# Graph attention: messages in three bfloat16 parts, queries as float32 products

### Which function is being tuned?

```python
Qh = (x @ Wq.T + bq).reshape(n, H, D); Kh = ...; Vh = ...      # n = 12500, H = 4, D = 16
Ee = (edge_attr @ We.T + be).reshape(-1, H, D)
score = (Kh[src] * Qh[dst] * (1.0 / np.sqrt(D)) * Ee).sum(-1)
score = jnp.exp(jnp.clip(score, -5.0, 5.0))
msg = Vh[src] * score[..., None]
wV = jax.ops.segment_sum(msg, dst, num_segments=n)
```

### What was edited?

Each message is split during the attention into three bfloat16 parts: ScalarE copies the high part, VectorE subtracts it, ScalarE copies the middle part, VectorE subtracts that into the low part. The sum of messages is then five bfloat16 products with 192 columns, two groups behind instead of one, and VectorE adds the three parts with a reduction before it adds them to the nodes. Queries stay float32, so layer two no longer splits them on GpSimd, and a group's queries are five float32 products instead of fifteen bfloat16 ones; the zeroing product before them is gone. ScalarE's square reads the edges in the strided order and the Relu works in place, in float32. GpSimd's waits for queries stand at nine gathers of a ring's 125, each with a hold behind it, instead of at twelve groups.

```diff
+LEAD = QUERIES + 2
+QUERIED = 2
+PAUSES = 9
...
+        pauses = [i * RING * K // PAUSES for i in range(PAUSES)]
...
-                            if phase == 2 and at and at % 2 == 0:
-                                pool.wait_ge(p.query, T * RING + (at - 1))
...
                             for k in range(K):
+                                if phase == 2 and at * K + k in pauses:
+                                    pool.wait_ge(p.query, T * RING + (at + QUERIED))
+                                    hold(pool)
                                 row_gather(into[:, at % SLOTS, k, 0:width], src_ids[:, at, k:k + 1], p.got[at % SLOTS])
...
             for c in range(CHUNKS):
                 scale(c, d_two)
-                if c > 0:
-                    split_queries(c - 1)
-            split_queries(CHUNKS - 1)
...
                 for k in range(K):
-                    for s in range(SPLIT):
-                        mm = nc.tensor.matmul(to[:, k * D:(k + 1) * D], turned[:, k, :], block_rows[:, s * D:(s + 1) * D],
-                                              start=False, stop=False)
+                    mm = nc.tensor.matmul(to[:, k * D:(k + 1) * D], turned[:, k, :], block_rows, start=False, stop=False)
...
-                nc.tensor.matmul(ps_query[u][:, 0:K * D], ones16[:], zeros16[:], start=True, stop=False)
...
-                        of = (u - 1) % SLOTS
-                        pe.wait_ge(p.message, g + SLOTS)
-                        sum_messages(ps_node[(u + QUERIES) % SLOTS], hot32[:, of], message[:, of])
+                        of = (u - 2) % SLOTS
+                        pe.wait_ge(p.parted, g + 1)
+                        queries_follow = not (last and u + QUERIES >= SLOTS)
+                        sum_messages(ps_node[(u + QUERIES) % SLOTS], hot[:, of], message_parts[:, of], last=not queries_follow)
...
-                nc.scalar.activation(apart, ids, ACT.Square, bias=opposite[:, bass.ds(b, 1)]).then_inc(done, 1)
+                nc.scalar.activation(into, ids.rearrange("n (e k) -> n k e", k=K), ACT.Square, bias=opposite[:, bass.ds(b, 1)]).then_inc(done, 1)
                 act.wait_ge(done, count)
-                nc.scalar.activation(into, apart.rearrange("n (e k) -> n k e", k=K), ACT.Relu, bias=unit[:], scale=-1.0).then_inc(ready, 1)
+                nc.scalar.activation(into, into, ACT.Relu, bias=unit[:], scale=-1.0).then_inc(ready, 1)
...
+            def split_message(p, u, g):
+
+                act.wait_ge(p.message, g + SLOTS)
+                hold(act)
+                nc.scalar.copy(message_parts[:, u, :, 0:D], message[:, u]).then_inc(p.high, 1)
+                act.wait_ge(p.rest, g + 1)
+                hold(act)
+                nc.scalar.copy(message_parts[:, u, :, D:2 * D], message[:, u]).then_inc(p.middle, 1)
...
+            def join_sums(into, sums):
+                return v.tensor_reduce(into, sums.rearrange("p (s f) -> p f s", s=SPLIT), AX, ALU.add)
...
+            def rest_of_message(u, g):
+
+                dve.wait_ge(p.high, g + 1)
+                v.tensor_tensor(message[:, u], message[:, u], message_parts[:, u, :, 0:D], ALU.subtract).then_inc(p.rest, 1)
+
+            def low_part(u, g):
+
+                dve.wait_ge(p.middle, g + 1)
+                v.tensor_tensor(message_parts[:, u, :, 2 * D:], message[:, u], message_parts[:, u, :, D:2 * D], ALU.subtract).then_inc(p.parted, 1)
...
-                    dve.wait_ge(p.query, g + 1)
+                    dve.wait_ge(p.query, g + QUERIED + 1)
                     score_edges(s, u, g)
-                    if not (last and u + 1 == SLOTS):
-                        one_hot(g + 1, block_at(words[u + QUERIES + 2][1]), hot32[:, (u + 1) % SLOTS])
-
-                    dve.wait_ge(x.added, words[u + QUERIES][0] + 1)
-                    add_sums(words[u][1], ps_node[u])
+                    one_hot(g, block_at(words[u + LEAD][1]), hot[:, u])
                     weigh(u, g)
-                    extra_sums(words[u + QUERIES], g - 1)
+                    rest_of_message((u - 1) % SLOTS, g)
+                    join_sums(joined, ps_node[u]).then_inc(p.joined, 1)
+                    low_part((u - 1) % SLOTS, g)
+
+                    dve.wait_ge(p.joined, g + 1)
+                    dve.wait_ge(x.added, words[u + LEAD - 1][0] + 1)
+                    hold(dve)
+                    add_sums(words[u][1], joined)
+                    extra_sums(words[u + LEAD - 1], g - 1)
```

More of the change, by code:

```diff
@@ L120, in program @@
         sums_space = node_q[:].rearrange("p b f -> p (b f)").bitcast(F32)
+        queries32 = sums_space[:, 0:NB * D].rearrange("p (b f) -> p b f", b=NB)
         at = EE_A * 2 * PAIRS * D
@@ L179, in program @@
         after_h = node_h[:].rearrange("p b f -> p (b f)")
-        hot32 = after_h[:, 0:SLOTS * K * P].rearrange("p (u k n) -> p u k n", u=SLOTS, k=K)
-        at = SLOTS * K * P
-        hot32_x = after_h[:, at:at + K * P].rearrange("p (k n) -> p k n", k=K)
+        part = K * ROW // 2
+        message_parts = after_h[:, 0:SLOTS * part].bitcast(BF16).rearrange("p (u k f) -> p u k f", u=SLOTS, k=K)
+        at = SLOTS * part
+        hot_x = after_h[:, at:at + K * P // 2].bitcast(BF16).rearrange("p (k n) -> p k n", k=K)
+        at += K * P // 2
+        joined, joined_x = after_h[:, at:at + D], after_h[:, at + D:at + 2 * D]
+        at += 2 * D
+        hotT_x = after_h[:, at:at + K * P].rearrange("p (k n) -> p k n", k=K)
         at += K * P
[L184 to L188, removed]
+        q_block_x = after_h[:, at:at + D]
+        at += D
         edge_ids = after_h[:, at:at + SLOTS * K * P].bitcast(I32).rearrange("p (u e) -> p u e", u=SLOTS)
         at += SLOTS * K * P
[L192 to L197, removed]
+        hotT = after_h[:, at:at + SLOTS * K * P].rearrange("p (u k e) -> p u k e", u=SLOTS, k=K)
+        at += SLOTS * K * P
+        q_block = after_h[:, at:at + SLOTS * D].rearrange("p (u f) -> p u f", u=SLOTS)
+        at += SLOTS * D
+        assert at <= NB * 2 * D
         squares = after_h[:, NB * D:].rearrange("p (b f) -> p b f", b=NB)
@@ L205, in program @@
         total = sb("total", [P, 2, CH], F32)
-        raw_queries = message[:].rearrange("p u k d -> p (u k d)")[:, 0:3 * CH * D].rearrange("p (a i f) -> p a i f", a=3, i=CH)
-        assert 3 * CH <= SLOTS * K
         var = sb("var", [P, NB], F32)
@@ L230, in program @@
         zero = sb("zero", [P, 1], F32)
-        zeros16 = sb("zeros16", [P, K * D], BF16)
+        zeros16 = sb("zeros16", [P, ROW], BF16)
         bias = sb("bias", [P, 2, D], F32)
@@ L256, in program @@
         assert at + 2 * GC <= NB * 2 * D
-        table = sb("table", [1, G + QUERIES + 8], I32)
+        table = sb("table", [1, G + LEAD + 8], I32)
         tables = attention_space[0:1].bitcast(I32)
@@ L271, in program @@
         ps_query = (ps_q, ps_kv[:, 512:1024], ps_e, ps_kv[:, 0:512], ps_sum)
-        ps_node = [bank[:, K * D:(K + 1) * D] for bank in ps_query]
+        ps_node = [bank[:, K * D:K * D + ROW] for bank in ps_query]
         assert len(ps_query) == SLOTS and QUERIES + 1 < SLOTS
         ps_main = [bank[:, half * (D + 1):(half + 1) * (D + 1)] for bank in (ps_sum, ps_q) for half in range(2)]
-        ps_extra = ps_hot32[:, 0:D]
+        ps_extra = ps_hot32[:, 0:ROW]
         ps_further = ps_hot32[:, 0:D + 1]
@@ L372, in __init__ @@
                     self.message = sem("att_message")
+                    self.high, self.rest, self.middle, self.parted = (sem(f"att_{n}") for n in ("high", "rest", "middle", "parted"))
+                    self.joined = sem("att_joined")
         class Stage:
@@ L394, in __init__ @@
                 self.query = sem("x_query")
-                self.hot32, self.summed, self.added = sem("x_hot32"), sem("x_summed"), sem("x_added")
+                self.hot, self.summed, self.joined, self.added = (sem(f"x_{n}") for n in ("hot", "summed", "joined", "added"))
         sum_x, sum_h, att, extra = Pass("sx"), Pass("sh"), Pass("att"), Extra()
@@ L400, in program @@
         d_kvq, d_end = Stage("kvq", layer=True, table=True), Stage("end", norm=True)
-        split_step, split_done = sem("split_step"), sem("split_done")
         edges_v = edges.rearrange("g p c -> p g c")
@@ L431, in group_words @@
             _, words = nc.values_load_multi_w_load_instructions(
-                table[0:1, bass.ds(turn * SLOTS + (QUERIES + 1 - ahead), n)],
+                table[0:1, bass.ds(turn * SLOTS + (LEAD - ahead), n)],
                 engines=[engine], min_val=0, max_val=2**31 - 1,
@@ L679, in scale @@
                 nc.gpsimd.tensor_tensor(z, z, over_features(std[:, c * CH:(c + 1) * CH]), ALU.mult).then_inc(d.normed, 1)
[L681 to L693, removed]
             gather(sum_x, sum_x.summed, 0, x, sum_rows, D)
@@ L921, in queries, with sum_messages @@
                 nc.tensor.matmul(ps_query[u][:, 0:1], ones16[:], zeros16[:, 0:1], start=False, stop=True).then_inc(p.query, 1)
-            def sum_messages(to, one_hots, messages):
```

(108 more changed lines are left out.)

### Where does the old version spend its time?

One profiled execution on the slowest core, in us unless ns is written; L12 is line 12 of the kernel. 1 busy time (PEld: TensorE's weight loads), 2 busy tenths in 40 slices (PEclk: granted clock), 3 DMA queues, 4 the chain that ended last, 5 costly groups with the idle time before them and its releaser, 6 DMA issues.

```text
span 10419.7 us, 192542 instructions
## 1 busy us (share of the span) xinstructions
PE 7048.3 (68%) x51633; PEld 6243.5 (60%) x51634; DVE 4888.4 (47%) x11774; ACT 2814.1 (27%) x4770; POOL 7754.7 (74%) x8221
## 2 busy tenths in 40 slices
PE   6777777777776767777777677555566666666665
PEld 5656666666666556566666566555555555556665
DVE  4444444444444344344444445445555555555555
ACT  1111111111111111111111113444444445555554
POOL 6777777777775777777777776777777777777776
PEclk8778778787777777777777777555555555555555
DMA  3222222222222222222222222444444444444443
GB/s 80 67 67 73 67 67 69 67 68 66 67 68 61 54 55 54 54 59 54 55 54 56 55 54 81 130 132 132 131 132 132 131 132 132 133 131 131 132 132 108
DMA packets 951617, 917.13 MB, mean 88 GB/s; under 512 B 484896, under 2 KB 740544, under 8 KB 950544
## 3 DMA queue, kind: packets, MB, share of 16 engines
q1 hardware_dynamic: 605345, 430.43, 15.2%
q0 software_dynamic: 260000, 369.16, 14.0%
q10 hardware_dynamic: 85325, 105.63, 2.9%
HBM read 789.35 MB, written 115.24 MB: 87 GB/s over the span
## 4 chain that ended last, share of the span: by engine, by line
POOL 46%; issue 23%; PE 18%; DVE 5%; DMA 4%; DVEq 2%; POOLq 1%; ACT 1%; SPq 0%; ACTq 0%
POOL kv L627 46%; PE ps_sum L725 3%; PE ps_kv L756 3%; PE ps_q L725 3%; PE ps_e L742 2%; PE ps_hot L725 2%; DMA kv<-in_x,src_ids 2%; DMA kv<-h_rows,src_ids 2%; PE ps_kv L765 1%; DVE between L1308 1%; PE ps_kv L774 1%; PE ps_t L734 1%; ACT node_q L1039 1%; PE ps_e L740 1%; DMA kv<-kv_rows,src_ids 1%
## 5 line engine op out<-in xcount | busy, mean ns | idle before, releaser
L627 POOL DMA_INDIRECT kv<-kv_rows,src_ids x3125 | 2951.0, 944 | 952.8 <-issue 946.4
L627 POOL DMA_INDIRECT kv<-h_rows,src_ids x2500 | 2363.1, 945 | 822.2 <-issue 787.4
L627 POOL DMA_INDIRECT kv<-in_x,src_ids x2500 | 2361.5, 945 | 801.4 <-issue 752.6
L725 PE MATMUL ps_sum<-kv,hot 128*128 128x65 f32 x5000 | 901.8, 346 | 699.6 <-DMA kv<-h_rows,src_ids 346.1
L725 PEld LDWEIGHTS ps_sum<-kv,hot 128*128 128x128 f32 x5000 | 860.0, 262 | 761.6 <-issue 760.9
L1088 ACT ACTIVATE node_h<-node_h,unit 128x640 bf16<-128x640 f32 x722 | 1041.0, 1442 | 23.6
L756 PE MATMUL ps_kv<-between,hot 128*128 128x490 bf16 x2500 | 792.6, 459 | 272.3 <-DVE between L1308 206.2
L725 PE MATMUL ps_q<-kv,message 128*128 128x65 f32 x5000 | 744.5, 304 | 303.7 <-DMA kv<-h_rows,src_ids 158.2
L725 PEld LDWEIGHTS ps_q<-kv,message 128*128 128x128 f32 x5000 | 713.6, 222 | 375.9 <-issue 374.0
L925 PE MATMUL ps_kv<-message,node_h 128*128 128x64 f32 x2510 | 589.1, 420 | 463.3 <-DVE message L1522 407.3
L1308 DVE TENSOR_SCALAR between<-ps_t,message 128x980 bf16<-128x980 f16 x1250 | 897.0, 718 | 0.0
(11 more groups left out here) (253 smaller groups left out, 11843.0 us busy)
## 6 DMA issues: line engine op xcount, KB each, us to landing
node_h<-in_dst SPq DMA_DIRECT2D x625, 320.0 KB, 4.1
node_q<-in_edge_attr SPq DMA_DIRECT2D x125, 480.0 KB
edge_space<-ee_rows SPq DMA_DIRECT2D x125, 480.0 KB
kv<-kv_rows,src_ids POOLq DMA_INDIRECT x3125
kv<-in_x,src_ids POOLq DMA_INDIRECT x2500
node_q<-in_edge_attr SPq DMA_DIRECT2D x125, 320.0 KB
kv<-h_rows,src_ids POOLq DMA_INDIRECT x2500, 2.4
edge_space<-ee_rows SPq DMA_DIRECT2D x125, 320.0 KB
```

Of the source, the lines that this page charges most:

```text
L627: nc.gpsimd.indirect_dma_start(out=into_slot, out_offset=None, in_=table_rows, in_offset=bass.IndirectOffsetOnAxis(ap=ids, axis=0),).then_ ...
L725: mm = nc.tensor.matmul(to[:, 0:D + 1], one_hots[:, k, :], sum_rows[:, u, k, :], start=(k == 0), stop=(k == K - 1))
```

### What were the times without the change?

| what | value |
|---|---|
| time, median of 3 | 10461.68 us (10459.35 to 10465.48) |
| the profiled execution: its own time / its span | 10421.49 us / 10419.7 us |
| GpSimd busy | 7754.7 us (74%) |
| TensorE matmuls / weight loads busy | 7048.3 us (68%) / 6243.5 us (60%) |
| VectorE / ScalarE busy | 4888.4 us (47%) / 2814.1 us (27%) |
| share of the chain that ended last | GpSimd 46%, issue 23%, TensorE 18%, VectorE 5% |

### Did it help?

New time over old: 1.0116, so slower.

The changed kernel takes 10561.76 us (median of 9, 10552.25 to 10594.83). The kernel before, timed on the same chips, takes 10447.76 us (median of 10). The ratio is 1.0116, 95% interval 1.0101 to 1.0131: slower by 1.2%, 114 us between the medians and some 120 us by the ratio. The forecast was 10468 us, no change, with a range up to 10505 us.

What follows compares the result with a forecast made beforehand. GpSimd's gathers were taken to set the attention's pace, with the added VectorE and ScalarE work beside that path; 10462 - 3 + 5 + 4 = 10468 us, range 10446 to 10505.

Steps and rivals of the forecast that it cites:

- Nothing in the diff touches a gather.: Attention stage: GpSimd's 3125 gathers stay at 944 ns each, one every 1.249 us, 3904 us in all.
- about 5.0 us: Attention: VectorE's 3.3 us a group plus two subtractions, a 1.3 us reduction and 0.4 us of waits, against 6.24 us.
- 0.4 us of waits: Attention: VectorE's wait in each group for ScalarE's two copies of message parts, some 0.4 us.
- Each second block costs about 2.6 us.: Attention: each of the 97 second blocks adds about 2.6 us to VectorE, and likewise to ScalarE.
- The share of a third: Late attention: second blocks crowd there, and a third of the groups have one.
- the 5.9 to 6.2 us forecast: Late attention: VectorE's time a group including second blocks, against the 6.24 us of a group's gathers.
- a few us behind: End of the attention: VectorE may finish a few us late.
- The slower case: Late attention: VectorE passes 6.24 us in the last 200 groups, GpSimd stalls on full slots, about 10520 us; slower 0.20.
- handovers between VectorE and ScalarE: Attention: the slower end's stated reason, handovers costing 0.5 us more than allowed.
- the 0 to 3 us forecast: Layer two: GpSimd already waits 0.65 us for VectorE before scaling, so dropping its splits saves only 0 to 3 us.
- 5 us forecast: Tail after the gathers: the last split, one more sum and five joins add about 5 us.
- a few us at most: Attention: making GpSimd's twelve waits for queries in a ring nine returns at most a few us.

### Why was the prediction wrong?

**Where the time went.** The two profiled executions compare stretch by stretch:

| stretch | before us | after us | difference |
|---|---|---|---|
| sum passes, to the first scaling in layer two | 6376.1 | 6422.2 | +46.1 |
| layer two, to the first gather of keys and values | 88.0 | 85.6 | -2.4 |
| the 3125 gathers | 3902.8 | 4005.9 | +103.1 |
| last gather to the end | 52.8 | 74.3 | +21.5 |

The last three rows give +122.2 us, inside the 106 to 137 us that the ratio's interval makes of 10448 us. The first row is not the change's: nothing there was edited, and four variants of the changed kernel took 6372.3 to 6388.9 us for it. The changed kernel's profiled execution was itself 28 us above its median, and that of the kernel before 26 us below.

**The main cause, with its two parts.** VectorE's new work in the attention slows GpSimd's gathers of key and value rows, which set the pace: they took 4005.9 us instead of 3902.8. About half is direct: 313 of 3125 gathers were lengthened by 169 ns on average, 53 us, nearly all of them where a gather began under one of the two new subtractions. With the second input of the two subtractions taken from PSUM, everything else alike, the gathers fell back from 961 to 944 ns. The other half is that VectorE cannot keep up in the last quarter: 50 us of waits, and a backlog that the tail then has to work off. With VectorE's one-hot of each group left out, all long gaps vanished, though every wait still stood in the program. With both edits the gathers took 3901.5 us against 3902.8 us of the kernel before; the kernel took 10451 us where the kernel before took 10429 us beside it, slower by 0.22% (0.05 to 0.38%), of which 11 us stand behind the last gather. The granted TensorE clock fell from 0.54 to 0.50 late in the attention, but it was 0.50 with both edits as well, so it is not the cause.

**"Nothing in the diff touches a gather."** The step kept each gather at 944 ns because no instruction of GpSimd changed, and it failed: they took 961 ns. In the kernel before, every VectorE instruction of the attention with two tensor inputs had one in SBUF and the other in PSUM; the new subtractions have both in SBUF, where a gather's list of indices lies too. In the changed kernel 140 gathers began under the weighing of the values alone, which has one input in each memory, and none of them took over 0.95 us. With the second input of the subtractions in PSUM, none of the 526 gathers that began under them was lengthened. The Trainium skill, "SBUF — State Buffer", section "Who interferes with whom", says that a VectorE instruction with two SBUF inputs contends with a GpSimd instruction that reads SBUF, because its second input comes through a shared read interface. The trace agrees, with 169 ns on average for a gather that was hit. The same section infers that such an instruction leaves the generation of descriptors alone. Here the gather, which also reads its list of indices from SBUF, was lengthened; whether the reading or the descriptors were held up, no run shows.

**VectorE at "about 5.0 us" a group.** The forecast added the new subtractions, the reduction and 0.4 us of waits to VectorE's busy time, and this listed work was sized well: a group without a second block, from its start to the next group's start, takes 5.16 us. Missing was the turn of the loop. Once in five groups, where VectorE goes round the loop and reads its next table words, it stands still for about 3 us more, 0.6 us a group, which makes 5.8 us before any second block, against the 6.24 us in which GpSimd offers a group. The trace before had it already. There a cycle with a second block took up to 10.15 us across the end of a turn (9681.59 to 9691.74) and 7.07 us within one (9943.84 to 9950.91). Timeline of VectorE in the kernel before (start us, length us, instruction, [idle before]):

```profile
9681.59 0.50 DVE L1513 TENSOR_TENSOR ps_t<-kv,ps_sum 128x320 f32<-128x320 f32 x1 [2.78 <-DMA kv<-kv_rows,src_ids]
...
9691.74 0.50 DVE L1513 TENSOR_TENSOR ps_t<-kv,ps_q 128x320 f32<-128x320 f32 x1 [3.13 <-issue]
...
9943.84 0.49 DVE L1513 TENSOR_TENSOR ps_t<-kv,ps_kv 128x320 f32<-128x320 f32 x1 [2.77 <-DMA kv<-kv_rows,src_ids]
...
9950.91 0.50 DVE L1513 TENSOR_TENSOR ps_t<-kv,ps_e 128x320 f32<-128x320 f32 x1
```

In plain groups it was hidden, because VectorE had to wait for the gathers anyway.

**"Each second block costs about 2.6 us."** Undersized. The block costs VectorE 2.7 to 3.0 us, and it costs again when ScalarE prepares it and makes another group's weights late by up to 1.1 us: 24 of groups 500 to 600 got them late, 0.24 us a group on average. The share of a third was too high, 27 of these 100 groups have a second block. Together, 5.16 us, 0.6 us for the stop, 0.8 us for the blocks and 0.24 us for late weights are 6.8 us; measured were 6.74 us a group there, instead of the 5.9 to 6.2 us forecast, against 6.24 us offered. Without the stop it would be 6.1 us, an estimate (6.74 less 0.6), below what GpSimd offers. No run took away the stop or the second blocks by themselves, so how the excess divides among them is read from the trace. The forecast of "a few us behind" became 15.6 us at the last group (its scores began 19.3 us after the last gather, 3.7 us before the change) on top of the 50 us of waits.

**The slower case.** The forecast named it: VectorE passes 6.24 us in the last 200 groups and GpSimd stalls. The stalls cost about what was priced, 50 us, and the backlog 16 us more. The reason named, handovers between VectorE and ScalarE 0.5 us above the allowance, was at most a part: the plain cycle was 0.16 us above 5.0 us and the late weights cost 0.24 us a group, while the stop at a turn, not in the forecast, cost 0.6 us. The lengthened gathers were not in it at all. A chance of 0.20 was too low for a stage forecast to run at 95 to 99% of its limit.

**What held.** Taking the splits off GpSimd in layer two returned 2.4 us, within the 0 to 3 us forecast, since GpSimd did wait for VectorE there. The tail without the backlog grew by 5.9 us (5 us forecast). Bringing the old twelve waits back in place of the nine gave 10571 us, ratio 1.0136 to the kernel before, no gain, which fits the forecast that their number is worth a few us at most.

### What carries over to other kernels?

When GpSimd issues the transfers that set the pace, look at the memories of VectorE's inputs as well as its busy time: here two inputs in SBUF lengthened gathers that began under the instruction, and one in PSUM did not. When work moves to an engine with slack, take its cycle in the worst stretch, from start to start and with the loop's own stop in it, before calling it off the path. Here five slots hid a cycle 8% above the pace for a while; it then showed as waits of another engine, and moving those waits returned nothing.

### What did the runs show of the hardware?

- A gather of 0.94 us that begins more than about 0.03 us into a 0.49 us subtraction with two SBUF inputs grows by what is left of the subtraction less 0.12 to 0.13 us. So did all 293 gathers that began under one and took over 980 ns: 0.43 us left gave +0.30 us, 0.35 us left gave +0.22 us. The longest gather took 1.27 us.
- When the gather begins between 0.03 us before and about 0.03 us after the subtraction's start, the subtraction grows instead, from 0.49 to at most 0.56 us, and the gather keeps its 0.94 us. Of the 861 subtractions that began later under a gather, none took over 0.50 us.
- An addition of 64 columns with two float32 inputs in SBUF, 0.23 us long, lengthened the 314 gathers that began under it by 4 ns on average, and 236 of the 727 additions took 0.25 to 0.30 us.
- VectorE's stop at a turn of a loop that reads table words into registers was about 3.0 us longer than a step within the turn: 8.22 us against 5.16 us (medians) from one group's start to the next.
